# A recommender kernel: the low part of one weight chunk made on TensorE, digits doubled on VectorE, and a ring of counts read at once

### What does this kernel compute?

```python
B, M, N, D, C = (1024, 100, 5000, 256, 625)
b, n = (x.shape[0], W1.shape[1])        # x: B x M ids in 0..N
bipr = jnp.zeros((b, n + 1), jnp.float32)
bipr = bipr.at[jnp.arange(b)[:, None], x].set(1.0)
bipr = bipr[:, :-1]
h = bipr @ W1.T + b1                    # W1: D x N
return h @ W2.T + b2                    # W2: C x D
```

### What does the change do?

TensorE makes the low part of chunk 3: it multiplies the identity with the whole weights into two free PSUM banks, subtracts the high part with a negated identity, and ScalarE copies the result out. This stands between the counting bursts of tile 0, where two of the three groups of keep-warm matmuls stood. GpSimd makes the other nine low parts, and all ten chunks are used split, the last one as two matmuls of 256 columns for each high digit. VectorE makes the digits of tiles 2 to 7 in float, each written twice, where ScalarE widened integers before, and the cut of a tile moves behind the second block of masks. Three bursts of tile 0 are counted in four equal slots of 8 rows, and one Sign reads all four. Tile 1's first layer is broken off at 19 and 32 instead of 17 and 31.

```diff
-EARLY_BURSTS = [burst_from(row, SHORT_STEPS) for row in range(0, 96, 32)] + [burst_from(96, [0, 11, 22, 28, 32])]
+EARLY_BURSTS = [burst_from(row, [0, 8, 16, 24, 32]) for row in range(0, 96, 32)] + [burst_from(96, [0, 11, 22, 28, 32])]
...
-WHOLE_CHUNKS = [9]
+TENSOR_CHUNK = 3
+POOL_CHUNKS = [c for c in range(CHUNKS) if c != TENSOR_CHUNK]
...
-FIRST_HI_BEFORE = [17, 31]
+FIRST_HI_BEFORE = [19, 32]
 HI_BEFORE = [15, 31]
 WARM_UP = 14
-KEEP_WARM = [8, 8, 5]
+KEEP_WARM = 8
...
+        with nc.sbuf_tensor("y_place", [TILE, 2, CLASSES], f32r) as y_place:
+
+            minus_ident = y_place[:, 0, 0:P]
...
+        def half_chunk(n):
+            first = TENSOR_CHUNK * CHUNK_HI + n * CHUNK_HI // 2
+            return slice(first, first + CHUNK_HI // 2)
+
+
+        made_psum = [place.rearrange("p (k d) -> p k d", d=D) for place in (fin[:, :], acc[:, BANK:2 * BANK])]
...
-                if c in WHOLE_CHUNKS:
-                    pool.wait_ge(w1_used, WHOLE_CHUNKS.index(c) + 1)
...
-            for c in range(CHUNKS):
+            for c in POOL_CHUNKS:
...
-            def cut(t, wrap, x_new, low, high):
+            def cut_first():
+
+                x, wrap = ids_i[:, rows_of(0)], lows_i[:, :].bitcast(f32)
+                nc.vector.tensor_scalar(wrap, x, 0.0, float(N_IDS + 1), ALU.is_lt, ALU.mult).then_inc(vec_chain, 1)
+                dve.wait_ge(vec_chain, 1)
+                nc.vector.tensor_tensor(x, x, wrap, ALU.add).then_inc(vec_chain, 1)
+                dve.wait_ge(vec_chain, 2)
+                nc.vector.tensor_scalar(lows_i[:, :], x, LO - 1, None, ALU.bitwise_and).then_inc(vec_chain, 1)
+                nc.vector.tensor_scalar(x, x, LO_BITS, None, ALU.arith_shift_right).then_inc(digits_int, 1)
+
+            def cut(t):
 
                 x = ids_i[:, rows_of(t)]
-
-                cuts = t if t == 0 else t - 1
-                if cuts > 0:
-                    dve.wait_ge(digits_int, cuts)
-                nc.vector.tensor_scalar(wrap, x, 0.0, float(N_IDS + 1), ALU.is_lt, ALU.mult).then_inc(vec_chain, 1)
-                dve.wait_ge(vec_chain, 3 * cuts + 1)
-                nc.vector.tensor_tensor(x_new, x, wrap, ALU.add).then_inc(vec_chain, 1)
-                dve.wait_ge(vec_chain, 3 * cuts + 2)
-                nc.vector.tensor_scalar(low, x_new, LO - 1, None, ALU.bitwise_and).then_inc(vec_chain, 1)
-                nc.vector.tensor_scalar(high, x_new, LO_BITS, None, ALU.arith_shift_right).then_inc(digits_int, 1)
-
-            def cut_past_gpsimd(t):
-
-                cut(t, wrap_psum, id_psum, lows_i[:, :], ids_i[:, rows_of(t)])
+                links = 3 * (t - 1)
+                nc.vector.tensor_scalar(wrap_psum, x, 0.0, float(N_IDS + 1), ALU.is_lt, ALU.mult).then_inc(vec_chain, 1)
+                dve.wait_ge(vec_chain, links + 1)
+                nc.vector.scalar_tensor_tensor(id_psum, x, MIDDLE, wrap_psum, ALU.subtract, ALU.add).then_inc(vec_chain, 1)
+                dve.wait_ge(vec_chain, links + 2)
+                twice = id_psum.unsqueeze(2).broadcast_to([IDS, TILE, 2])
+                nc.vector.tensor_scalar(highs[:, rows_of(t), :], twice, ROUND, ROUND, ALU.add, ALU.subtract)\
+                    .then_inc(vec_chain, 1)
+                dve.wait_ge(vec_chain, links + 3)
+                nc.vector.tensor_tensor(lows[:, rows_of(t), :], twice, highs[:, rows_of(t), :], ALU.subtract)\
+                    .then_inc(digits_ready, 1)
...
+            dve.wait_ge(const_made, 3)
+            nc.vector.tensor_scalar(minus_ident, ident[:, :], -1.0, None, ALU.mult).then_inc(minus_made, 1)
             dve.wait_ge(ids_landed[0], 16)
 
-            first_low, first_high = lows_i[:, :], ids_i[:, rows_of(0)]
-            cut(0, first_low.bitcast(f32), first_high, first_low, first_high)
+            cut_first()
...
+            one_hot(1, 3)
             dve.wait_ge(ids_landed[1], 16)
-            cut_past_gpsimd(2)
-            one_hot(1, 3)
+            cut(2)
             dve.wait_ge(small_landed, 3 * 16)
             for t in range(TILES - 1):
 
                 if t + 2 < TILES:
                     one_hot(t + 2, 0)
                 add_halves(t)
-                if t + 3 < TILES:
-                    cut_past_gpsimd(t + 3)
                 if t + 2 < TILES:
                     one_hot(t + 2, 1)
+                if t + 3 < TILES:
+                    cut(t + 3)
+                if t + 2 < TILES:
                     finish(t)
...
-            def widen_tile(t):
-
-                act.wait_ge(digits_int, max(t, 1))
-                less_middle = lambda to, low: nc.scalar.activation(to, low, ACT.Copy, bias=-MIDDLE)
-                times_lo = lambda to, high: nc.scalar.activation(to, high, ACT.Copy, scale=float(LO))
-                if t > 0:
-                    widen(less_middle, lows, lows_i[:, :], t)
-                widen(times_lo, highs, ids_i[:, rows_of(t)], t).then_inc(highs_first if t == 0 else digits_ready, 1)
...
+            def take_low():
+
+                act.wait_ge(low_in_psum, 1)
+                for n, place in enumerate(made_psum):
+                    last = nc.scalar.activation(w_parts[:, half_chunk(n), 1, :], place, ACT.Copy)
+                last.then_inc(tensor_low_ready, 1)
+
+            def ring_to_bits(burst):
+                lo, hi = bursts_of(0)[burst][0][0], bursts_of(0)[burst][-1][1]
+                rows = (hi - lo) // COUNT_SLOTS
+                act.wait_ge(counted, steps_until(0, hi - 1))
+                nc.scalar.activation(
+                    bits[:, 0, :, lo:hi].rearrange("p k (n b) -> p k n b", n=COUNT_SLOTS),
+                    counts[:, :, 0:rows * HI].rearrange("p n (b k) -> p k n b", k=HI), ACT.Sign)\
+                    .then_inc(bits_ready, COUNT_SLOTS)
...
-            widen_tile(0)
+            act.wait_ge(digits_int, 1)
+            times_lo = lambda to, high: nc.scalar.activation(to, high, ACT.Copy, scale=float(LO))
+            widen(times_lo, highs, ids_i[:, rows_of(0)], 0).then_inc(highs_first, 1)
             split_high(0)
             split_high(1)
-            burst_to_bits(0, 0)
+            ring_to_bits(0)
             split_high(2)
-            burst_to_bits(0, 1)
+            ring_to_bits(1)
             split_high(3)
             split_high(4)
-            burst_to_bits(0, 2)
+            ring_to_bits(2)
             burst_to_bits(0, 3)
             for c in range(5, CHUNKS - 2):
                 split_high(c)
+            take_low()
             burst_to_bits(1, 0)
             split_high(CHUNKS - 2)
             load_left(0)
             split_high(CHUNKS - 1)
             load_left(2)
-            widen_tile(2)
             load_left(4)
             burst_to_bits(1, 1)
             load_left(6)
                         burst_to_bits(t + 2, burst)
                     if burst == 0:
                         take_hT(t)
-                    if burst == 0 and t + 3 < TILES:
-                        widen_tile(t + 3)
...
             def keep_warm(times):
                 for _ in range(times):
-                    nc.tensor.matmul(fin[:, 0:P], ident[:, :], ident[:, :], start=True, stop=True)
+                    nc.tensor.matmul(acc[:, 0:P], ident[:, :], ident[:, :], start=True, stop=True)
+
+            def whole_to_psum(n):
+                nc.tensor.matmul(made_psum[n], ident[:, :], w1_s[:, half_chunk(n), :], start=True, stop=False)
+
+            def less_high_part():
+                pe.wait_ge(minus_made, 1)
+                pe.wait_ge(w_high_ready, TENSOR_CHUNK + 1)
+                for n in range(2):
+                    last = nc.tensor.matmul(made_psum[n], minus_ident, w_parts[:, half_chunk(n), 0, :],
+                                            start=False, stop=True)
+                last.then_inc(low_in_psum, 1)
...
-                    if t == 1 and k % CHUNK_HI == 0:
-                        pe.wait_ge(w_low_ready, k // CHUNK_HI + 1)
...
-            def first_tile(c, last_one=False):
+            def first_tile(c):
+                if c == TENSOR_CHUNK:
+                    pe.wait_ge(tensor_low_ready, 1)
+                else:
+                    pe.wait_ge(w_low_ready, POOL_CHUNKS.index(c) + 1)
                 for k in range(c * CHUNK_HI, (c + 1) * CHUNK_HI):
-                    if c in WHOLE_CHUNKS:
-                        if k % CHUNK_HI == 0:
-                            pe.wait_ge(w_landed[c], 16)
-                        last = nc.tensor.matmul(acc[:, 0:D], bits[:, 0, k, :].bitcast(f32), w1_s[:, k, :],
-                                                start=False, stop=False)
-                    else:
-                        if k % CHUNK_HI == 0:
-                            pe.wait_ge(w_low_ready, c + 1)
-                        last = nc.tensor.matmul(acc[:, 0:BANK], bits[:, 0, k, :],
-                                                w_parts[:, k].rearrange("p x d -> p (x d)"), start=(k == 0),
-                                                stop=(last_one and (k + 1) % CHUNK_HI == 0))
```

(46 more changed lines are left out.)

### Where does the old version spend its time?

One profiled execution on the slowest core, in us unless ns is written; L12 is line 12 of the kernel. 1 busy time (PEld: TensorE's weight loads), 2 busy tenths in 40 slices (PEclk: granted clock), 3 DMA queues, 4 the chain that ended last, 5 costly groups with the idle time before them and its releaser, 6 DMA issues.

```text
span 136.2 us, 3453 instructions
## 1 busy us (share of the span) xinstructions
PE 129.8 (95%) x1496; PEld 108.4 (80%) x1496; DVE 110.2 (81%) x101; ACT 65.8 (48%) x146; POOL 79.6 (58%) x51
## 2 busy tenths in 40 slices
PE   4989899999999999999999999999999999999991
PEld 4879778877878888788879887888888887888870
DVE  2999999999998999799979999799979994210132
ACT  4479984972654446171907182535526270711110
POOL 2699999990039999705990399327951399120000
PEclk9999999999999999999999999999999999999999
DMA  3999994454510210021002100120002100200004
GB/s 81 361 348 349 349 298 164 67 82 91 79 6 4 92 6 0 0 102 1 0 0 99 2 5 0 40 56 5 0 0 100 4 0 5 94 0 0 5 17 171
DMA packets 14811, 10.49 MB, mean 77 GB/s; under 512 B 6996, under 2 KB 13544, under 8 KB 14796
## 3 DMA queue, kind: packets, MB, share of 16 engines
q1 hardware_dynamic: 13564, 9.09, 22.7%
q10 hardware_dynamic: 1232, 1.18, 5.0%
HBM read 7.69 MB, written 2.58 MB: 75 GB/s over the span
## 4 chain that ended last, share of the span: by engine, by line
PE 87%; DVE 7%; DMA 2%; ACT 1%; issue 1%
PE acc L519 47%; PE counts L499 18%; PE acc L535 6%; PE fin L551 6%; DVE hot L328 6%; PE acc L551 4%; DMA ids_i<-ids 2%; PE acc L546 1%; PE counts L556 1%; PE acc L530 1%; ACT bits L418 1%; PE fin L505 1%; DVE y L393 1%; DVE lows L366 0%; DVE ids_i L306 0%
## 5 line engine op out<-in xcount | busy, mean ns | idle before, releaser
L328 DVE TENSOR_TENSOR hot<-lows,digit_bank 100x8192 bf16<-100x8192 bf16 (+4 forms) x22 | 71.5, 3248 | 0.0
L519 PE MATMUL acc<-w_parts,bits 128*128 128x512 f32 x274 | 66.1, 395 | 0.0
L418 ACT ACTIVATE bits<-counts 128x480 fp32r<-128x480 f32 (+3 forms) x97 | 43.4, 540 | 46.4 <-PE counts L499 46.4
L519 PEld LDWEIGHTS acc<-w_parts,bits 128*128 128x128 f32 x274 | 50.4, 188 | 10.5 <-issue 0.4
L499 PEld LDWEIGHTS counts<-hot 100*128 100x128 bf16 x1024 | 27.9, 96 | 5.1 <-DVE hot L328 3.7
L275 POOL TENSOR_TENSOR left_terms<-w_left,left_bits 128x2048 f32<-128x2048 f32 x6 | 21.6, 3604 | 15.7 <-DMA left_bits<-left_dram 15.6
L499 PE MATMUL counts<-hot 100*128 100x40 bf16 x1024 | 29.4, 180 | 1.1 <-DVE hot L328 1.0
L282 POOL TENSOR_TENSOR left_terms<-left_terms 128x1024 f32<-128x1024 f32 (+2 forms) x18 | 26.4, 1466 | 1.4
L328 DVE TENSOR_TENSOR hot<-highs,digit_bank 100x2560 bf16<-100x2560 bf16 (+4 forms) x22 | 24.6, 1118 | 0.0
L249 POOL TENSOR_TENSOR w_parts<-w_place,w_parts 128x1024 fp32r<-128x1024 f32 x10 | 23.4, 2375 | 0.0
L288 POOL TENSOR_TENSOR h_high<-h_high,left_terms 128x256 f32<-128x256 f32 x6 | 4.4, 733 | 20.2 <-ACT h_high L427 20.1
(11 more groups left out here) (37 smaller groups left out, 47.7 us busy)
## 6 DMA issues: line engine op xcount, KB each, us to landing
w_place<-w SPq DMA_DIRECT2D x10, 512.0 KB, 9.4
out<-y SPq DMA_DIRECT2D x7, 312.5 KB, 2.6
w_left<-w ACTq DMA_DIRECT2D x4, 256.0 KB, 8.3
w_s<-w SPq DMA_DIRECT2D x1, 625.0 KB, 7.9
b_s<-b SPq DMA_DIRECT2D x1, 312.5 KB, 8.9
ids_i<-ids SPq DMA_DIRECT2D x1, 300.0 KB
out<-y ACTq DMA_DIRECT2D x1, 128.0 KB, 2.3
out<-y SPq DMA_DIRECT2D x1, 128.0 KB, 2.1
```

The costliest lines, as they stand in the source:

```text
L328: last = nc.vector.tensor_tensor(hot[:, lo:hi, at:at + width].rearrange("m b (v w) -> m b v w", w=2), digits[:, rows, :].unsqueeze(2).broa ...
L418: nc.scalar.activation(bits[:, t % 2, :, lo:hi], counts[:, (steps_until(t, lo) - 1) % COUNT_SLOTS, 0:(hi - lo) * HI].rearrange("p (b k) -> ...
L519: last = nc.tensor.matmul(acc[:, half * BANK:(half + 1) * BANK], bits[:, half, k, :], w_parts[:, k].rearrange("p x d -> p (x d)"), start=( ...
```

### How long did it take before?

| What | Value |
|---|---|
| median of 3 runs | 138.62 us (137.85 to 139.94) |
| the profiled execution's own time | 138.01 us |
| its span in the profile | 136.2 us |
| busy: TensorE matmuls | 129.8 us (95%) |
| busy: TensorE weight loads | 108.4 us (80%) |
| busy: VectorE | 110.2 us (81%) |
| busy: ScalarE | 65.8 us (48%) |
| busy: GpSimd | 79.6 us (58%) |
| the chain that ended last, on TensorE | 87% |
| granted TensorE clock, mean | 1.00 (2.4 GHz) |

### What did the forecast say?

TensorE was taken to bound the kernel from 17.18 us almost to the end, at 2.4 GHz. Terms of -0.7 + 0.4 + small waits, about -0.3 us, from 138.4 gave 138.1 us, 80% range 137.2 to 139.1.

### What happened to the run time?

Run time went up by 1.4%.

The changed kernel takes 140.60 us (median of 6 runs, 139.02 to 141.72) against 138.06 us before (6 runs), a ratio of 1.0141 with a 95% interval of 1.0081 to 1.0202: it is slower, by 0.8 to 2.0%. One number needs its clock beside it: two runs had a mean granted TensorE clock of 1.00 and took 139.02 and 139.19 us, three had 0.984 to 0.988 and took 140.51 to 140.80 us, and one at 0.974, of 141.72 us, is left out of the ratio. So there are two losses to find: about 1.0 us at full clock, and about 1.5 us more in the executions in which the clock fell.

A forecast was written before the change was run, and what follows sets the result against it.

The forecast's parts named there:

- a base of 138.4: Starting time for the sum, taken between the old kernel's median of 138.62 and the profiled execution's 138.01 us.
- the strongest way to the other side: TensorE nearly idle 14.7 to 17.6 us: clock 1.2 GHz, first 3 us of products half speed, 141.5 us; slower-by-over-2% chance 0.04.
- the sum: Whole kernel: -0.7 + 0.4 + small waits, about -0.3 us, taken from 138.4 us.
- GpSimd's last low part: Before tile 1: GpSimd's last chunk ends near 30.3 us, just when TensorE wants it; tile 1 starts near 30.85.
- The stall of GpSimd ahead of chunk 5: First tile: GpSimd stalls near 16.7 us for the split of chunk 5, which ScalarE reaches at 18.6.
- One read of a whole ring of counts: Tile 0's counting: one ScalarE read of 1,280 counts delays burst 4 from 15.3 to 15.8; first product slips 0.4 us.
- The last chunk used split: Last chunk on TensorE: unsplit 1.73 us, split in two halves an estimated 1.05; gain about 0.7 us.
- VectorE's digits: Steady tiles: digits cost perhaps 0.4 us more, against 0.94 us of idle before each y; nothing lost.

### Why was the prediction wrong?

The forecast was 138.1 us within 137.2 to 139.1, a small gain on a base of 138.4; the kernel came out at 140.6 us, against a base of 138.06. The main cause is TensorE's clock: in three of the five runs that the ratio counts it was granted less, and they took about 1.5 us more than the two at full clock (140.51 to 140.80 against 139.02 and 139.19). The rest, about 1.0 us, is a start 0.48 us late and a new wait of 0.96 us in the first tile, less the 0.68 us gained on the last chunk, and VectorE's longer cuts.

- **The clock, named as the strongest way to the other side and given almost no chance.** The forecast saw that TensorE would stand nearly idle between 14.7 and 17.6 us and put the fall at 141.5 us, but gave slower by over 2% a chance of 0.04 and put no such term in the sum. This is the step that failed. The full clock in the old profile was taken for a property of the kernel; it was bought by its keep-warm matmuls. With only the last five of those taken out of the old kernel, the median went from 137.74 to 139.22 us and, in the profiled run, the 20 first products from 4.83 to 6.27 us, with the clock at 1.2 GHz until about 20 us. With seven put into the two idle stretches of the changed kernel, nine of ten runs lay within 138.53 to 138.86 us, and none of the ten had a mean clock below 0.995. The size was overrated: the forecast's 141.5 us is 3.4 above its 138.1, and the fall cost about 1.5. The profile of the changed kernel itself has the full clock; where the clock falls was read from a variant with the same two idle stretches (only a weight split of ScalarE moved ahead), and its mean of 0.988 fits the 0.984 to 0.988.
- **GpSimd's last low part "ends near 30.3, just when TensorE wants it."** Wrong one chunk earlier. The low part of a chunk needs the high part that ScalarE splits off first. The stall of GpSimd ahead of chunk 5 was foreseen, and it measured 1.76 us, but GpSimd's next wait was not: ScalarE reaches the split of chunk 8, the last but one, only behind the bits of tile 1's first burst, GpSimd idles 0.68 us more, and TensorE waits 0.96 us. GpSimd's last part ended at 31.16 us. With that split moved ahead as well as the keep-warm matmuls put in, the ratio to the old kernel fell from 1.0070 to 1.0038, and the wait to 0.29 us.
- **One read of a whole ring of counts, put at 0.4 us later.** Right: 0.48 us. With one read for each slot put back, and nothing else, the first product stood at 17.18 us again and the last matmuls began 0.54 us earlier.
- **The last chunk used split, put at 0.7 us less.** Right: 1.73 us became 1.05. One step of its working was wrong without harm: a chunk was taken as a quarter of the 4.83 us of 20 products, which are five chunks of four; the estimate of 1.05 that went into the sum did not rest on it.
- **VectorE's digits, put at 0.4 us more with "nothing lost" in the steady tiles.** Right there (0.94 us of idle before a y became 0.55), but wrong for the first pass: VectorE has no idle time until tile 2's masks, the cut takes 1.62 us instead of 1.06, and those masks begin 0.57 us later. With the ring read, the late split and the idle clock all mended, tile 1 started 0.3 us earlier than in the old kernel, but the chain then went through VectorE's masks, and the last matmuls began 0.27 us later than in the old one. At its first y the old kernel's VectorE had a lead of 0.56 us on TensorE; the longer cuts used it up, so the gain of 0.68 us on TensorE could not come through. The time of that variant was 1.0030 of the old kernel's (1.0018 to 1.0043); part of this lies outside the profiled span and stays open.

### What carries over to other kernels?

Before filler on TensorE is replaced by useful work, price its clock: take out some filler in the old kernel and see whether the first stretch behind it still runs at full rate, in several runs and not in one profile. A cheaper step on the busiest engine is worth at most the lead of the engine that feeds it, so write down when each feeder would be ready, for every chunk, and not only for the last one. When an engine loses a piece of work, ask for whom it then waits.

### What had not been expected of the hardware

TensorE's clock fell to 1.2 GHz after idle stretches of only about 1 us: 1.01 and 1.00 us in one kernel, 1.07 and 0.58 us in another. It fell, for about 3.4 us, in the middle of or just ahead of a run of back-to-back products, and came back while they ran. The same program did it in some executions and not in others: with one read for each slot put back, which leaves idle stretches of 0.51, 0.16 and 0.58 us, six runs of ten had a mean clock of 0.985 to 0.988 and four had 1.00; what decides that stays open. None of the 43 runs of the old kernel beside the experiments was below 0.997. One Sign over four PSUM banks, 1,280 elements, took 1.23 us, less than three reads of single banks with 1.39 us, and was still the worse choice: it cannot start before the last row is counted and frees no bank before its end, so that the fourth burst of counts began at 15.70 us instead of 15.20.
